# First attention layer: row-tiled scores, one weighing block, the softmax sums spread by DMA, and a new order of the row

### What is the reference?

```python
q, k, v = proj(wq), proj(wk), proj(wv)
g = jax.nn.sigmoid(proj(wg_w) + wg_b.reshape(1, NH, C, 1, 1))
bias = jnp.einsum('hc,bcij->bhij', wb, x)
scores = jnp.einsum('bhcij,bhcik->bhijk', q, k) * scale + bias[:, :, None, :, :]
a = jax.nn.softmax(scores, axis=-1)
o = g * jnp.einsum('bhijk,bhcik->bhcij', a, v)
o = o.transpose(0, 2, 1, 3, 4).reshape(B, C * NH, H_Z, W_Z)
return jnp.einsum('oc,bcij->boij', wrep_w, o) + wrep_b.reshape(1, C_Z, 1, 1)
```

### What does the change do?

The scores of the first layer read the split queries and keys where they lie, with matmuls 64 rows high, in three products of parts for each head, the two heads of a pair alternating. The stacking DMAs are gone. The scores come in two blocks of two heads: heads 0 and 1 of the next row, and heads 2 and 3 of the current one; they have four PSUM banks, and the transposed probabilities have one instead of two. All four heads of a row are weighed in one block. The reciprocals are turned by a 32 x 32 block transpose on VectorE, written to DRAM and read back spread over the partitions, and GpSimd multiplies them in; the transposes of the widened sums and the copy behind them are gone. The query projection runs a row further ahead. Heads 0 and 1 are transposed at the beginning of a row and 2 and 3 at its end, and VectorE instead of ScalarE copies the transposed head 3.

```diff
         psJ = [ps[:, b, :].rearrange("p (t j) -> p t j", t=2) for b in (4, 5, 6)]
+        psS0 = [ps[:, b, :].rearrange("p (t k) -> p t k", t=JT) for b in range(4)]
+        psT0 = ps[:, 4, :].rearrange("p (t j) -> p t j", t=JT)
+        psJ0 = [ps[:, b, :].rearrange("p (t j) -> p t j", t=2) for b in (5, 6)]
...
+            def store_sums(r, par):
+                sp.wait_ge(S0["turned"], r + 1)
+                wait(sp, r_loaded, r * (16 * HH0) - 16 * HH0)
+                sp.dma_start(sums_dram[par].rearrange("c (s j) -> s c j", j=SQ), rturned[:]).then_inc(r_stored, 16)
+
+            def spread_sums(r, par):
+                sp.wait_ge(r_stored, r * 16 + 16)
+                wait(sp, S0["og"], r)
+                for hh in range(HH0):
+                    sp.dma_start(rspread[hh * D0:(hh + 1) * D0],
+                                 sums_dram[par, 0:NH0 * JT].rearrange("(m g t) q -> g m (t q)", m=MT, g=HH0)[hh]
+                                 .partition_broadcast(D0)).then_inc(r_loaded, 16)
...
+            def normalise_outputs(r):
+                pool.wait_ge(S0["gate"], r + 1)
+                pool.wait_ge(r_loaded, r * (16 * HH0) + 16 * HH0)
+                wait(pool, S0["out"], r)
+                nc.gpsimd.tensor_tensor(og_sb[:], gr_sb[:], rspread, ALU.mult).then_inc(S0["og"], 1)
...
-            def scores0(r, h, par, nth):
-                g = r * NH0 + h
-                if h == 0:
-                    pe.wait_ge(l0_stacked[par], nth * (16 * 4 * HH0))
-                wait(pe, S0["exp"], g * 2 - 2)
-                m, hh = h // HH0, h % HH0
+            def scores0(r, m, par):
+
+                wait(pe, S0["exp"], (r * NH0 - NH0 + m * HH0 + HH0) * 2)
                 for t in range(JT):
-                    for a in range(2):
-                        last = mm(psS[h % 2][:, t, :], stacked0[:, par, hh, 0, m, t * P:(t + 1) * P],
-                                  stacked0[:, par, hh, 1 + a, m, :], start=(a == 0), stop=(a == 1))
-                last.then_inc(S0["s"], 1)
+                    for n, (a, c) in enumerate(PARTS):
+                        for hh in range(HH0):
+                            rows = slice(hh * D0, (hh + 1) * D0)
+                            last = mm(psS0[m * HH0 + hh][:, t, :], qk_sb[rows, par, a, m, t * P:(t + 1) * P],
+                                      qk_sb[rows, par, 2 + c, m, :], start=(n == 0), stop=(n == 2))
+                last.then_inc(S0["s"], HH0)
...
+            def turn_probs0(r, h):
+                pe.wait_ge(S0["exp"], (r * NH0 + h) * 2 + 2)
+
+                if h == 0:
+                    wait(pe, S0["ptv"], r)
+                else:
+                    pe.wait_ge(S0["pt"], r * 3 + h)
+                for t in range(JT):
+                    for u in range(JT):
+                        last = nc.tensor.transpose(psT0[:, u, t * P:(t + 1) * P],
+                                                   p_sb[:, h, t, u * P:(u + 1) * P], ident_sb[:])
+                last.then_inc(S0["t"], 1)
+
+            def weigh_values0(r, par):
+
+                pe.wait_ge(S0["ptv"], r + 1)
+                pe.wait_ge(S0["ve"], r + 1)
+                wait(pe, S0["gate"], r)
+                for m in range(MT):
+                    for u in range(JT):
+                        for hh in range(HH0):
+                            h, lo = m * HH0 + hh, hh * D0
+                            last = mm(psO[lo:lo + D0, m, :], v_sb[:, par, u, h * D0:(h + 1) * D0],
+                                      pT_sb[:, par * NH0 + h, u, :],
+                                      start=(u == 0), stop=(u == JT - 1), skip_group_check=True)
+                last.then_inc(S0["av"], 1)
...
-                for h in range(NH0):
-                    if nxt and h == 0:
-                        if k1 % 2 == 0:
-                            pe.wait_ge(S0["ln"], (b + (k == 3)) * 2 + k1 // 2 + 1)
-                        wait(pe, S0["ge"], r + 1)
-                        project(0, split0["q"]).then_inc(S0["q"], 1)
-                        wait(pe, S0["ve"], r + 1)
-                        project(1, split0["k"]).then_inc(S0["k"], 1)
-                    if cur:
-                        scores0(r, h, k % 2, b * 2 + k // 2 + 1)
-                    if prv and h == 2:
-                        wait(pe, S0["fin"], r - 1)
-                        turn_sums(S0, r - 1, 2)
-                    if cur and h >= 2:
-                        turn_probs(S0, r, h - 2, NH0)
-                    if prv and h < 2:
-                        turn_probs(S0, r - 1, h + 2, NH0)
-                    if prv and h == 1:
-                        weigh_values(S0, r - 1, 0, NH0, D0, (k - 1) % 2)
-                    if prv and h == 2:
-                        weigh_values(S0, r - 1, 1, NH0, D0, (k - 1) % 2)
-                    if nxt and h == 2:
-                        pe.wait_ge(S0["qe"], r + 2)
-                        project(0, split0["g"]).then_inc(S0["g"], 1)
-                    if nxt and h == 3:
-                        pe.wait_ge(S0["ke"], r + 2)
-                        for t in range(JT):
-                            for n, (a, c) in enumerate(PARTS):
-                                last = mm(psJ[1][:, t, :], xr[a][:, t * P:(t + 1) * P], split0["v"][:, c, :],
-                                          start=(n == 0), stop=(n == 2))
-                        last.then_inc(S0["v"], 1)
-                    if prv and h == 3:
-                        pe.wait_ge(S0["gate"], r)
-                        for m in range(MT):
-                            last = mm(psJ[2][:, 0, :], wrep_sb[:, m, :], og_sb[:, m, :],
-                                      start=(m == 0), stop=(m == MT - 1))
-                        last.then_inc(S0["out"], 1)
+                two_on = not (isinstance(r, int) and r + 2 >= H)
+                k2 = (k + 2) % 4
+                xr2 = [xparts[:, k2 // 2, a, (k2 % 2) * W:(k2 % 2 + 1) * W] for a in range(2)]
+                if nxt and not cur:
+                    pe.wait_ge(S0["ln"], 1)
+                    project(0, split0["q"], xr).then_inc(S0["q"], 1)
+                if cur:
+                    turn_probs0(r, 0)
+                if nxt:
+                    wait(pe, S0["ve"], r + 1)
+                    wait(pe, S0["fin"], r - 1)
+                    project(1, split0["k"], xr).then_inc(S0["k"], 1)
+                if cur:
+                    scores0(r, 1, k % 2)
+                    turn_probs0(r, 1)
+                if prv:
+                    weigh_values0(r - 1, (k - 1) % 2)
+                if nxt:
+                    pe.wait_ge(S0["qe"], r + 2)
+                    project(0, split0["g"], xr).then_inc(S0["g"], 1)
+                    pe.wait_ge(S0["ke"], r + 2)
+                    scores0(r + 1, 0, (k + 1) % 2)
+                    for t in range(JT):
+                        for n, (a, c) in enumerate(PARTS):
+                            last = mm(psJ0[1][:, t, :], xr[a][:, t * P:(t + 1) * P], split0["v"][:, c, :],
+                                      start=(n == 0), stop=(n == 2))
+                    last.then_inc(S0["v"], 1)
+                if cur:
+                    turn_probs0(r, 2)
+                if nxt and two_on:
+                    if k2 % 2 == 0:
+                        pe.wait_ge(S0["ln"], (b + (k == 2)) * 2 + k2 // 2 + 1)
+                    pe.wait_ge(S0["ge"], r + 2)
+                    project(0, split0["q"], xr2).then_inc(S0["q"], 1)
+                if cur:
+                    turn_probs0(r, 3)
+                if prv:
+                    if nxt:
+                        pe.wait_ge(S0["ve"], r + 2)
+                    else:
+                        pe.wait_ge(S0["fin"], r - 1)
+                    pe.wait_ge(S0["og"], r)
+                    for m in range(MT):
+                        last = mm(psJ0[1][:, 0, :], wrep_sb[:, m, :], og_sb[:, m, :],
+                                  start=(m == 0), stop=(m == MT - 1))
+                    last.then_inc(S0["out"], 1)
...
+            def exponentials0(r, h, par):
+                act.wait_ge(S0["max"], r * NH0 + h + 1)
+                wait(act, S0["t"], r * NH0 + h - 3)
+                for t in range(JT):
+                    nc.scalar.activation(p_sb[:, h, t, :], psS0[h][:, t, :], ACT.Exp,
+                                         bias=nmax[:, par, 2 * h + t:2 * h + t + 1], scale=-1.0,
+                                         accum_out=rsum[:, par, 2 * h + t:2 * h + t + 1]).then_inc(S0["exp"], 1)
+
+            def copy_turned0(r, h, par):
+                act.wait_ge(S0["t"], r * NH0 + h + 1)
+                wait(act, S0["av"], r - 1)
+                nc.scalar.activation(pT_sb[:, par * NH0 + h], psT0, ACT.Copy).then_inc(S0["pt"], 1)
...
-                for h in range(NH0):
-                    if nxt and h == 0:
-                        wait(act, l0_stacked[par], (b * 2 + (k - 1) // 2 + 1) * (16 * 4 * HH0))
-                        act.wait_ge(S0["q"], r + 2)
```

(153 more changed lines are left out.)

44 lines of the change are left out of this document (21 added, 23 removed).

### What did one profiled run look like?

The page is one execution under the profiler, slowest core; times in us unless marked ns, Lnnn a source line. Parts: engine busy times, 40 slices in busy tenths (PEclk is TensorE's granted clock), DMA queues, the critical chain, the costliest instruction groups (busy, mean ns, idle before and its releaser), DMA issues.

```text
span 4802.9 us, 136268 instructions
## 1 busy us (share of the span) xinstructions
PE 4579.5 (95%) x40196; PEld 3592.0 (75%) x40196; DVE 3959.4 (82%) x12015; ACT 3806.7 (79%) x11656; POOL 2185.5 (46%) x1950
## 2 busy tenths in 40 slices
PE   4549999999999999999999989999999999999999
PEld 0007777777777777777777767888888888888887
DVE  6767888888888888888888878888888888888888
ACT  3437888888888888888888868888888888888887
POOL 3005555555555555555555543333333333333333
PEclk7869999999999999999999999999999999999999
DMA  8974555555555555555545533444444444444443
GB/s 331 336 273 128 134 137 138 135 133 132 135 138 136 136 132 133 135 139 135 136 131 133 137 98 101 105 106 106 106 106 106 106 106 106 106 106 107 107 105 92
DMA packets 492432, 648.94 MB, mean 135 GB/s; under 512 B 82672, under 2 KB 319600, under 8 KB 492400
## 3 DMA queue, kind: packets, MB, share of 16 engines
q1 hardware_dynamic: 492400, 648.55, 48.9%
HBM read 242.42 MB, written 70.25 MB: 65 GB/s over the span
## 4 chain that ended last, share of the span: by engine, by line
PE 92%; DMA 3%; SPq 2%; DVE 1%; issue 1%; ACT 1%; POOL 0%; POOLq 0%; DVEq 0%; ACTq 0%
PE ps L560 18%; PE ps L576 16%; PE ps L599 11%; PE ps L655 10%; PE ps L539 10%; PE ps L550 5%; PE ps L637 5%; PE ps L585 4%; PE ps L631 3%; PE ps L703 3%; PE ps L691 3%; DMA abuf<-in_ln_b_dram 1%; DMA p_sb<-in_ln_b_dram 1%; PE ps L507 1%; PE ps L665 1%
## 5 line engine op out<-in xcount | busy, mean ns | idle before, releaser
L743 ACT ACTIVATE p_sb<-ps,nmax 128x256 f32<-128x256 f32 x4096 | 1922.9, 481 | 496.7 <-DVE nmax L912 483.7
L912 DVE CUSTOM_DVE_ANT_0 ps<-ps,nbias 128x256 f32<-128x256 f32 x4096 | 1654.7, 448 | 343.9 <-PE ps L550 224.6
L560 PE MATMUL ps<-ident_sb,p_sb 128*128 128x128 f32 x8192 | 1230.5, 273 | 0.4 <-ACT p_sb L743 0.4
L749 ACT ACTIVATE pT_sb<-ps 128x512 f32<-128x512 f32 x1664 | 1003.2, 603 | 123.0 <-PE ps L560 118.8
L560 PEld LDWEIGHTS ps<-ident_sb,p_sb 128*128 128x128 f32 x8192 | 960.1, 141 | 21.7 <-ACT p_sb L743 1.0
L743 ACT ACTIVATION_READ_ACCUMULATOR p_sb<-ps,nmax 128x1 f32 x4096 | 856.9, 209 | 0.0
L576 PE MATMUL ps<-pT_sb,v_sb 128*64 128x256 f32 (+1 forms) x8192 | 829.1, 388 | 0.0
L945 DVE SCALAR_TENSOR_TENSOR qk_sb<-ps,qk_sb 128x512 f16<-128x512 f32 x768 | 528.7, 688 | 200.4 <-ACT qk_sb L767 195.5
L539 PE MATMUL ps<-stacked 128*128 128x256 f16 x4096 | 618.0, 274 | 4.5 <-DMA stacked<-qk_sb 2.8
L422 POOL TENSOR_TENSOR sqr<-x 128x512 f32<-128x512 f32 x128 | 133.3, 1041 | 1004.9 <-DVE x L977 1004.9
L912 DVE DVE_READ_ACCUMULATOR2_ANT nmax<- 128x1 f32 x4096 | 577.3, 141 | 0.0
(11 more groups left out here) (129 smaller groups left out, 8048.5 us busy)
## 6 DMA issues: line engine op xcount, KB each, us to landing
stacked<-qk_sb SPq DMA_DIRECT2D x3072, 64.0 KB, 2.0
stacked<-qk_sb SPq DMA_DIRECT2D x1024, 128.0 KB, 2.3
x_in<-in_x_dram SPq DMA_DIRECT2D x128, 256.0 KB, 3.1
w_in<-in_ln_w_dram SPq DMA_DIRECT2D x128, 256.0 KB, 3.4
b_in<-in_ln_b_dram SPq DMA_DIRECT2D x128, 256.0 KB, 3.6
x_dram<-x SPq DMA_DIRECT2D x128, 256.0 KB, 2.2
ya<-x_dram SPq DMA_DIRECT2D x128, 256.0 KB, 2.7
out_dram<-sq SPq DMA_DIRECT2D x128, 256.0 KB, 2.2
```

The lines of the kernel that those rows point to most:

```text
L560: last = nc.tensor.transpose(psT[h % 2][:, u, t * P:(t + 1) * P], p_sb[:, h % 4, t, u * P:(u + 1) * P], ident_sb[:])
L743: nc.scalar.activation(p_sb[:, h % 4, t, :], psS[h % 2][:, t, :], ACT.Exp, bias=nmax[:, par, 2 * h + t:2 * h + t + 1], scale=-1.0, accum_o ...
L749: nc.scalar.activation(pT_sb[:, h], psT[h % 2], ACT.Copy).then_inc(S["pt"], 1)
L912: last = v.tensor_tensor_reduce(psS[h % 2][:, t, :], psS[h % 2][:, t, :], nbias[:, h, t, :], 1.0, BIG, ALU.add, ALU.min, nmax[:, par, 2 * ...
```

### What were the times without the change?

| what | before |
|---|---|
| time, median of three runs | 4809.78 us |
| time of the profiled execution | 4804.68 us |
| span of the profiled execution | 4802.9 us |
| TensorE matmul (PE) busy | 4579.5 us, 95% |
| VectorE (DVE) busy | 3959.4 us, 82% |
| ScalarE (ACT) busy | 3806.7 us, 79% |
| GpSimd (POOL) busy | 2185.5 us, 46% |
| PE's share of the chain of waits | 92% |
| from 1000 to 2700 us, inside the first layer: PE, DVE, ACT, POOL busy | 1700.00, 1387.95, 1400.40, 979.23 us |
| granted TensorE clock in that stretch | 1.00 |

### Faster or slower?

The edit cost 4.4% of the run time.

The changed kernel takes 5024.69 us (median of 4 runs, 5013.96 to 5026.3) against 4808.67 us of the kernel before (4 runs): the ratio is 1.0443, with a 95% interval of 1.0425 to 1.0461. It is slower by 216 us. The kernel before took 4812.42 and 4814.84 us when it was measured beside the experiments, and the four runs of the changed kernel spread over 12 us, so a difference of a few us between two kernels says nothing.

What follows compares the result with a forecast made beforehand. A loop through all engines was taken to bound the first layer at 10.2 us a row against 9.66; 0.5 us more over 256 rows is about 130 us, taken as 110: 4920 us, 8 in 10 between 4690 and 5080.

Steps and rivals of the forecast that it cites:

- a loop through all engines: First layer: one bank for transposed heads, head 2's copy behind the next exponential; 10.2 us a row, PE idle about 1 us.
- the wait for the residual: First layer's key projection waits for the output's residual: idle 0.31, work 0.42, within a 1.3 us term of the loop.
- change-of-shape terms: PE's array changing shape around half-height score matmuls: two new changes at about 0.2 us each; one spared at weighing, about 0.15.
- the base: First layer of the kernel before: a row takes 9.66 us, all of it PE work, 256 times.
- PE's own work: First layer: PE's sum shrinks to about 9.0 us a row, with the widened sums' transposes (0.44 us) gone.
- The rival way: Loop closes below PE's 9.0 us; layer saves 0.5 to 0.65 us a row, near 4660 us; faster by over 0.2%: 0.29.
- the branch over 5100 us: First-layer scores: if half-height matmuls do not run side by side, the kernel goes over 5100 us; no separate chance given.

### Why the prediction held, and where its terms were off

The forecast was 4920 us, slower, between 4690 and 5080; the changed kernel took 5024.69 us against 4808.67. The direction and the mechanism were right, the size was half of what was measured: 110 us of 216. The range was wide and reached to both sides, with 0.67 for slower.

**The main cause: a loop through all engines, closed by the order in which ScalarE works.** The prediction said that the one bank for transposed heads, with the copy of head 2 behind the next row's head 0 exponential, would close a loop longer than the old row, and that PE would idle ahead of head 3. It does: 0.90 us a row (136.0 us in 151 rows), and a row of the first layer takes 10.53 us instead of 9.73. Moving that one copy ahead of the exponential, with no work changed, brought the kernel from 5024.69 to 4857.17 us. Four matmuls a row taken out of the query projection, which PE does while it waits, changed nothing (5024.02 us); four taken out of the key projection, which is on the loop, gave 4912.86 us, the full 112 us. The other half of the statement, that the bank cut from two to one closes the loop, was argued from the program's waits; no run gave the bank back.

**The terms of the loop.** It was forecast as 10.2 us and measured 10.44 us in one row and 10.62 in the next. In us, by the starts of the pieces in the chain of the row of 10.44:

| piece | forecast | measured |
|---|---|---|
| head 3's transposes, VectorE's copy, handovers | 1.5 | 1.53 |
| head 0's transposes, key projection with the residual's wait | 1.3 | 1.41 |
| scores of heads 2 and 3 | 0.75 | 0.76 |
| head 1's transposes | 0.45 | 0.59 |
| weighing | 1.8 | 1.88 |
| gate projection | 0.75 | 0.76 |
| scores of heads 0 and 1 with their end | 0.95 | 0.96 |
| bias and maximum | 0.9 | 0.98 |
| exponential | 0.9 | 0.92 |
| copy | 0.6 | 0.65 |
| handovers | 0.3 | in the rows above |

The measured rows add up to 10.44. Two terms were mis-sized most: the transposes directly behind half-height scores took 0.59 us instead of 0.44, and the wait for the residual came to more than was allowed for, above all in every other row (1.59 us instead of 1.41 up to the scores), where VectorE has three more semaphores to pass before the addition: it starts 0.28 us after the output's end, against 0.03 in the row of 10.44. The weighing and VectorE's bias and maximum were each 0.08 us short as well.

**What made the size half.** The loop as summed was 0.33 us a row too short, which is 84 us over 256 rows. The prediction then rounded its growth of 0.54 us a row to 0.5, 8 us, and took off 20 us because "some of my change-of-shape terms may be too high". The loop's terms with a change of shape in or ahead of them (both score blocks, head 1's transposes, the weighing, the gate projection) were too low, 4.70 us together where 4.95 were measured. Against this goes an error in the base: the prediction took 9.66 us for every row of the kernel before, but every other row takes 9.79, 9.73 on average, and that made its growth 18 us too large. These add up to about 95 of the missing 106 us.

**PE's own work shrank as forecast, but no kernel here reached it.** The prediction put it at 9.0 us a row, from 9.66. Added up from the groups of the chains where nothing holds them it is 8.97: four groups of transposes at 0.44, four projections at 0.66, the weighing 1.88, the output 0.87, two score blocks at 0.76, and 0.10 more for each of three projections that follow a change of shape. With both waits taken out by order alone (head 2's copy ahead of the exponential, and the scores of heads 2 and 3 ahead of the key projection that waits for the residual) the kernel took 4774.56 us and a row 9.59 us on average; a row in which GpSimd did not hold PE took 9.40 us (head 3's transposes at 2001.48 and 2010.88). In that row PE's timeline shows (start us, us, engine, what; L598 are head 3's and then head 0's transposes, L709 the output):

```profile
2000.63 0.82 PE L661 MATMUL ps<-xparts,q_parts 128*128 128x256 f16 x6
2001.48 0.42 PEld L598 LDWEIGHTS ps<-ident_sb,p_sb 128*128 128x128 f32 x4 [0.31 <-ACT pT_sb L830]
2001.48 0.66 PE L598 MATMUL ps<-ident_sb,p_sb 128*128 128x128 f32 x4
...
2002.03 1.13 PE L709 MATMUL ps<-og_sb,wrep_sb 128*128 128x256 f32 x4
...
2003.01 0.63 PE L598 MATMUL ps<-ident_sb,p_sb 128*128 128x128 f32 x4
```

From the end of the query projection (2001.45) to the end of head 0's transposes (2003.64) are 2.19 us for three groups that take 1.75 where nothing holds them (0.44, 0.87, 0.44). That difference of 0.44 us is practically all that lies between 9.40 and 8.97. The weight loads of the first group stood idle for 0.31 us until ScalarE had copied head 2, and the output starts 0.05 us after VectorE's copy of the values ends, at 2001.98 us. So the gap is made of short handovers, which PE's busy time covers because the ends of its matmuls are modelled. The rival way, PE's own sum with 4660 us, was not wrong in its sum; the loop shut it out, and behind the loop these handovers and the next wait, for GpSimd's product, did.

**What a change of shape costs.** A group behind a change takes longer: the value projection 0.76 us where it took 0.66 (read in the kernel with only head 2's copy moved, whose chain of waits holds it), head 1's transposes 0.59 where they took 0.44. That changing the tiling mode drains the array is what the Trainium skill says (TensorEngine Tiling (Array Packing), Key Properties). This trace fits it, with 0.10 to 0.15 us for each group that follows such a change. The prediction had 0.2 us for each half-height block; measured are about 0.10 in the block (0.76 against 0.66 for six full matmuls) and 0.10 to 0.15 in the group behind it.

**The half-height matmuls do run side by side.** That was the branch over 5100 us, and it did not come: 12 half-height matmuls take 0.76 us, change of shape included, where six full ones without a change take 0.66. One after another, at the 0.11 us of a full one, they would take 1.3.

**The new way of the sums is free in this order of work.** With the store, the spreading loads and their waits left out the kernel took 5025.37 us, against 5024.69 with them. The prediction had left this path out of its loop, and rightly. Whether it stays free once the loop is opened was not tried: in the kernel of 4774.56 us PE waits 0.21 us a row for GpSimd's product, GpSimd waits for its input loads, and the last of these lands 4.1 us after its issue (median), where it took 3.4 us in the kernel without the spreading loads.

### What carries over to other kernels?

Where PE (TensorE) is full and each engine works through a fixed order, ask of a new order first what length its loop has, from an instruction back to itself one row later through every engine; the longest loop and the fullest engine both bound the row. A buffer cut from two banks to one turns, by the program's waits, each copy's place in its engine's program into a link of that loop, so the copy goes ahead of whatever waits for a later result: here that move was worth 168 us. To tell such a loop from a lack of throughput, take the same small piece of work out at two places; if it pays fully at one and not at all at the other, order is what has to be changed, and work that must wait for another engine is put behind work that need not. When one loop is opened, look for the next: here PE's own sum of 8.97 us a row was never reached, since short handovers and then GpSimd with its loads held the row at 9.59. And take the base from several rows, not from one.

### What did the runs show of the hardware beyond what was expected?

- Half-height f16 weight loads are not shorter, but about two run at a time: the 3636 of the changed kernel from 1200 to 2800 us lasted 94 ns each, nearly what full-height ones did (98 ns in the kernel before), but kept the loading side busy for only 152.3 us, 42 ns each. The 12 of a score block took 0.55 us, the time of six full ones.

```profile
L574 PEld LDWEIGHTS ps<-qk_sb 64*128 64x128 f16 x3636 | 152.3, 94 | 78.2 <-issue 32.0 <-ACT p_sb L822 31.8
```

- Changing the array's shape charges the group that follows it, and by what the group is: 0.10 us for six f16 matmuls (0.76 against 0.66), 0.15 us for four f32 transposes (0.59 against 0.44). With a projection between the half-height scores and the transposes, the transposes took 0.44 us again. These prices are close to one weight load of each kind (98 ns in f16, 141 ns in f32). In the timeline the loads of such a group stand idle for about 0.2 us and start together with its matmuls, where otherwise they start 0.11 us ahead. That the price is one load left uncovered is a reading, not tested by a run.
- The spreading loads, 256 KB a row, did not move the time: without them the first layer's DMA traffic was about 50 GB/s instead of about 77, and the time was the same within 1 us. They did slow a neighbour: the last input load of a pair of rows (256 KB) landed 4.2 us after its issue with them and 3.4 us without, from 1200 to 2600 us, and GpSimd, which waits for that load, had time to spare in the changed kernel.
